# Attention and mixture of experts in one kernel: weight split, stored row layout, expert list and a GpSimd wait

## The diff under test

The split of w1 and w3 leaves the routing stage. In attention, the two matrices now come in 16 pieces of 352 columns (one expert's matrix each) through a ring of four; ScalarE rounds a piece and VectorE subtracts, four pieces before the router products at the start, and one at the end of group 0 in each of batches 0 to 11. w2 is loaded during batches 16 to 18. In the routing stage row `p * 64 + t` of the stored rows now holds token `t * 128 + p`, so that a store of 8 tiles writes 4160 contiguous bytes a partition; the pair lists are formed to match. The routing weights (share) are formed earlier on VectorE. The expert of each tile was a comparison over 136 x 8 values on all partitions with a reduction; now 128 x 8 values are compared twice, summed, and turned to one row by products with the identity. In the expert stage each gather waits for a further TensorE step (`front`), seven tiles back.

```diff
@@ attention
+        def pieces_at(b, g):
+            if b == FIRST:
+                return range(PIECE_RING) if g == GROUPS - 1 else ()
+            return (b + PIECE_RING,) if g == 0 and 0 <= b < PIECES - PIECE_RING else ()
...
+            def load_piece(c):
+                if c >= PIECE_RING:
+                    sp.wait_ge(piece_low, c - PIECE_RING + 1)
+                sp.dma_start(piece[:, c % PIECE_RING, :], (w1, w3)[c // E][:, piece_columns(c % E)]).then_inc(
+                    piece_landed[c % PIECE_RING], 16)
+            for c in range(PIECE_RING):
+                load_piece(c)
...
+                if b == -1:
+                    for c in range(PIECE_RING, 2 * PIECE_RING):
+                        load_piece(c)
+                if 0 <= b < PIECES - 2 * PIECE_RING:
+                    load_piece(b + 2 * PIECE_RING)
+                if W2_AT <= b < W2_AT + len(W2_PARTS):
...
+                    sp.dma_start(kept["w2"][0:m, i * E * D:(i + 1) * E * D], w2[c:c + m, :]).then_inc(w2_landed, 16)
@@ attention, ScalarE, end of a group
+                    for c in pieces_at(b, g):
+                        act.wait_ge(piece_landed[c % PIECE_RING], 16 * (c // PIECE_RING + 1))
+                        act.activation(kept["w_high"][:, piece_columns(c)], piece[:, c % PIECE_RING, :], ACT.Copy).then_inc(
+                            piece_high, 1)
@@ attention, VectorE, end of a group
+                    for c in pieces_at(b, g):
+                        dve.wait_ge(piece_high, c + 1)
+                        v.tensor_tensor(kept["w_low"][:, piece_columns(c)], piece[:, c % PIECE_RING, :],
+                                        kept["w_high"][:, piece_columns(c)].bitcast(F32), ALU.subtract).then_inc(
+                            piece_low, 1)
                 if b == FIRST:
                     router()
@@ routing, SyncE
-            for i, (w, landed) in enumerate(zip((w1, w3), raw_landed)):
-                sp.dma_start(w_raw[:, i * WIDE:(i + 1) * WIDE], w).then_inc(landed, 16)
...
-            rows = x1_rows.rearrange("(c t p) d -> c p t d", p=P, t=STORE)
+            rows = x1_rows.rearrange("(p t) d -> p t d", p=P)
             sp.wait_ge(weights_ready, 1)
             for c in range(tiles // STORE):
                 sp.wait_ge(scaled, c + 1)
-                sp.dma_start(rows[c], y_all[:, c * STORE:(c + 1) * STORE, :]).then_inc(x1_stored, 16)
+                at = slice(c * STORE, (c + 1) * STORE)
+                sp.dma_start(rows[:, at, :], y_all[:, at, :]).then_inc(x1_stored, 16)
@@ routing, ScalarE
-            for i, landed in enumerate(raw_landed):
-                act.wait_ge(landed, 16)
-                part = slice(i * WIDE, (i + 1) * WIDE)
-                act.activation(w_high[:, part], w_raw[:, part], ACT.Copy).then_inc(high_done, 1)
@@ routing, VectorE (the formulas of share moved up to here, unchanged)
+            for i, first in enumerate(sides_at):
+                last = v.tensor_scalar(passed[:, i, :], ends[:], -float(first), consts_at("partition"), ALU.add, ALU.is_le)
+            chain(last)
+            v.tensor_reduce(out=passed_sum[:], in_=passed[:], axis=AX.X, op=ALU.add).then_inc(passed_ready, 1)
...
-            for i in range(2):
-                dve.wait_ge(high_done, i + 1)
-                part = slice(i * WIDE, (i + 1) * WIDE)
-                v.tensor_tensor(w_low[:, part], w_raw[:, part], w_high[:, part].bitcast(F32), ALU.subtract)
-                take(turns - 2 + i)
-            chain(v.tensor_tensor(
-                ge_end[:], consts_at("iota")[:, 0:places].rearrange("p (i o) -> p i o", o=1).to_broadcast([P, places, E]),
-                ends[:].rearrange("p (o e) -> p o e", o=1).to_broadcast([P, places, E]), ALU.is_ge))
-            chain(v.tensor_reduce(out=expert_f[:], in_=ge_end[:], axis=AX.X, op=ALU.add))
-            v.tensor_scalar(expert_of[:], expert_f[:], E - 1.0, None, ALU.min)
+            take(turns - 2)
+            take(turns - 1)
+            dve.wait_ge(experts_listed, 1)
+            v.tensor_scalar(expert_of[0:1, :], ps_total[0:1, 0:places], E - 1.0, None, ALU.min)
...
-            chain(v.scalar_tensor_tensor(token[:], ps_keys[:, turns:turns + places], float(P), inside[:], ALU.mult,
-                                         ALU.add))
-            v.tensor_scalar(pairs[:, :, 0], token[:], -1.0, 0.0, ALU.add, ALU.max)
...
+            v.tensor_scalar(pairs[:, :, 0], at_row[:], -float(tiles), 0.0, ALU.add, ALU.max)
@@ routing, TensorE
+            pe.wait_ge(passed_ready, 1)
+            for i, first in enumerate(sides_at):
+                wide = min(P, places - first)
+                last = mm(ps_total[0:1, first:first + wide], passed_sum[:, i:i + 1], consts_at("ident")[:, 0:wide],
+                          start=True, stop=True)
+            last.then_inc(experts_listed, 1)
@@ experts, GpSimd
                 if s < n:
                     wait(pool, share_ready, s - ROWS_IN)
+                    front(pool, s - LEAD + BEHIND)
                     pool.indirect_dma_start(
                         out=xg[:, s % ROWS_IN, :], out_offset=None, in_=x1_rows,
```

More of the change, by code:

```diff
@@ L37, with attention @@
 Q_HIGH, K_LOW, Q_LOW, K_HIGH = range(4)
-def attention(nc, x, xt, wqkv, bqk, bv_columns, wo, wo_rows, bo, bo_columns, wg, cst, consts, kept, dense_rows):
+def attention(nc, x, xt, wqkv, bqk, bv_columns, wo, wo_rows, bo, bo_columns, wg, cst, consts, w1, w3, w2, kept,
+              dense_rows):
     y_all, mv_all, choice = kept["y"], kept["mv"], kept["choice"]
@@ L47, in attention @@
     FIRST, LAST = -3, n + 2
+    PIECES, PIECE_RING = 2 * E, 4
+    W2_PARTS = range(0, HIDDEN, P)
+    W2_AT = 16
     CHOSEN = 8
@@ L67, in attention @@
         averages = sb("averages", [P, P])
+        piece = sb("piece", [P, PIECE_RING, HIDDEN])
         bias_logits = sb("bias_logits", [P, E])
@@ L124, in attention @@
             sem, ("xb_ready", "y_ready", "stats_ready", "mv_ready", "y_kept"))
+        piece_landed = [sem(f"piece_landed{i}") for i in range(PIECE_RING)]
+        piece_high, piece_low, w2_landed = map(sem, ("piece_high", "piece_low", "w2_landed"))
         CHOICE_STEPS = 9
@@ L154, in turned_rows, with piece_columns @@
             return ps_o[0:2 * HEADS, L + k * P:L + (k + 1) * P]
+        def pieces_at(b, g):
+            if b == FIRST:
+                return range(PIECE_RING) if g == GROUPS - 1 else ()
+            return (b + PIECE_RING,) if g == 0 and 0 <= b < PIECES - PIECE_RING else ()
+        def piece_columns(c):
+            return slice(c * HIDDEN, (c + 1) * HIDDEN)
         FIRST_LOADS, CONST_LOADS = 2, 6
@@ L215, in _ @@
                     send_shift(b + 1, 3)
+                if b == -1:
[4 more added lines that the diff above has]
+                if W2_AT <= b < W2_AT + len(W2_PARTS):
+                    i, c = b - W2_AT, W2_PARTS[b - W2_AT]
+                    m = min(P, HIDDEN - c)
+                    sp.dma_start(kept["w2"][0:m, i * E * D:(i + 1) * E * D], w2[c:c + m, :]).then_inc(w2_landed, 16)
+            sp.wait_ge(w2_landed, 16 * len(W2_PARTS))
         @block.gpsimd
@@ L657, in _, with routing @@
                     router()
-def routing(nc, consts_at, w1, w3, w2, kept, x1_rows):
+def routing(nc, consts_at, kept, x1_rows):
     y_all, mv_all, choice = kept["y"], kept["mv"], kept["choice"]
@@ L712, in routing @@
         numbers_at, tiles_at = (sb(k, [P, turns, P], BF16) for k in ("numbers_at", "tiles_at"))
-        ge_end = sb("ge_end", [P, places, E])
-        expert_f = sb("expert_f", [P, places])
         second = kept["second"]
[L716 to L720, removed]
+        found, inside, empty, at_row, row = (
+            sb(k, [P, places]) for k in ("found", "inside", "empty", "at_row", "row"))
+        sides_at = range(0, places, P)
+        passed = sb("passed", [P, len(sides_at), E])
+        passed_sum = sb("passed_sum", [P, len(sides_at)])
         ps_behind = ctx.enter_context(nc.psum_tensor("ps_behind", [P, 512], F32))
@@ L734, in routing @@
             sem, ("located_ready", "listed", "numbers_taken", "tiles_taken", "marked_ready", "pairs_done"))
-        scaled, x1_stored, w2_landed, high_done = map(sem, ("scaled", "x1_stored", "w2_landed", "high_done"))
-        weights_ready = sem("weights_ready")
-        raw_landed = [sem(f"raw_landed{k}") for k in (1, 3)]
+        scaled, x1_stored, weights_ready = map(sem, ("scaled", "x1_stored", "weights_ready"))
+        passed_ready, experts_listed = sem("passed_ready"), sem("experts_listed")
         block = ctx.enter_context(nc.Block())
@@ L753, in _ @@
                 sp.wait_ge(scaled, c + 1)
-                sp.dma_start(rows[c], y_all[:, c * STORE:(c + 1) * STORE, :]).then_inc(x1_stored, 16)
+                at = slice(c * STORE, (c + 1) * STORE)
+                sp.dma_start(rows[:, at, :], y_all[:, at, :]).then_inc(x1_stored, 16)
             sp.wait_ge(x1_stored, 16 * (tiles // STORE))
-            sp.wait_ge(w2_landed, 16 * -(-HIDDEN // P))
         @block.gpsimd
```

(21 more changed lines are left out.)

## The program it belongs to

```python
def attn(x, qkv_w, qkv_b, out_w, out_b):
    q, k, v = split(x @ qkv_w.T + qkv_b)            # 16 heads of 8
    att = softmax(where(causal, q k^T / sqrt(8), -inf))
    return (att @ v) @ out_w.T + out_b

def moe(x, Wg, W1, W2, W3):                         # T = 8192, E = 8, TOPK = 2, H = 352
    w, idx = top_k(softmax(x @ Wg.T), 2)
    w = w / (w.sum(-1) + 1e-20)
    cw = zeros((T, E)).at[arange(T)[:, None], idx].add(w)
    h = silu(einsum('td,ehd->teh', x, W1)) * einsum('td,ehd->teh', x, W3)
    return einsum('te,ted->td', cw, einsum('teh,edh->ted', h, W2))

x = layernorm(x + attn(x))
x = layernorm(x + moe(x))
```

## Where the time went without the edit

| | us |
|---|---|
| median of 3 runs | 890.82 (889.78 to 891.43) |
| the profiled execution, its own time | 890.93 |
| its span in the trace | 889.2 |
| attention, to the last choice of experts | 0 to 446.5 |
| routing | 446.8 to 490.6 |
| experts, first gather to last scatter | 491.5 to 842.7 |
| results read back, added, normed, stored | 842.7 to 889.2 |
| busy: PE / DVE / ACT / POOL | 766.1 / 584.0 / 488.7 / 552.1 |
| ACT copy of one weight matrix (2816 columns), L778 | 2.55 |
| POOL scatter of one tile (L1104), mean | 0.986 |
| PE, one expert tile at full clock, start to start | 2.07 |

### One profiled run, no edit

How to read it: one execution, slowest core, us unless ns; L and a number is a source line. 1 busy time by engine, 2 the same in 40 slices (tenths; PEclk the granted TensorE clock), 3 DMA queues, 4 the chain that set the end, 5 groups by cost and what they waited for, 6 DMA issues and landing times. The chain is left out here.

```text
span 889.2 us, 22539 instructions
## 1 busy us (share of the span) xinstructions
PE 766.1 (86%) x7658; PEld 574.0 (65%) x7658; DVE 584.0 (66%) x1478; ACT 488.7 (55%) x1150; POOL 552.1 (62%) x719
## 2 busy tenths in 40 slices
PE   5899999999999999998724699797998797989786
PEld 3556666666666666655412599797987796988732
DVE  4678888888888888885299465554555454555455
ACT  1277777777777777777385243333343332333347
POOL 6146556666566665666420677777777777777643
PEclk9999999999999999999556699989899998999989
DMA  5244344444343434430059111112212111112188
GB/s 180 92 133 147 124 136 139 129 146 136 126 141 125 151 121 137 143 119 16 1 209 178 40 52 55 52 53 54 52 52 55 51 53 54 51 53 54 50 290 277
DMA packets 71596, 93.98 MB, mean 106 GB/s; under 512 B 10336, under 2 KB 50016, under 8 KB 71232
## 3 DMA queue, kind: packets, MB, share of 16 engines
q1 hardware_dynamic: 62640, 74.21, 26.5%
q0 software_dynamic: 8704, 17.98, 7.7%
q10 hardware_dynamic: 144, 0.35, 0.1%
HBM read 56.26 MB, written 34.14 MB: 102 GB/s over the span
## 5 line engine op out<-in xcount | busy, mean ns | idle before, releaser
L378 DVE TENSOR_REDUCE neg_max<-ps_s 128x6 f32<-128x768 f32 x256 | 240.9, 951 | 39.8 <-PE ps_s L565 31.9
L242 POOL TENSOR_SCALAR_AFFINE_SELECT probs<-probs 128x512 f32<-128x512 f32 x256 | 162.3, 634 | 157.4 <-ACT probs L313 156.8
L313 ACT ACTIVATE probs<-ps_st 128x768 f32<-128x768 f32 x256 | 207.5, 811 | 67.1 <-PE ps_st L579 66.3
L1097 POOL DMA_INDIRECT xg<-x_rows,pairs x136 | 131.6, 968 | 79.8 <-POOLq L680 38.6
L1123 ACT ACTIVATE act_a<-ps_a 128x352 f32<-128x352 f32 x136 | 63.2, 465 | 210.1 <-PE ps_xy L1237 206.9
L1104 POOL DMA_INDIRECT picked_rows<-rows_out,pairs x136 | 134.1, 986 | 44.3 <-issue 35.4
L1161 DVE TENSOR_TENSOR x_low<-ps_xy,x_high 128x128 fp32r<-128x128 f32 x136 | 39.7, 292 | 162.5 <-ACT x_high L1131 162.4
L559 PE MATMUL ps_s<-dense 32*128 32x256 f32 (+1 forms) x1024 | 117.9, 307 | 16.2 <-ACT probs L313 9.7
L559 PEld LDWEIGHTS ps_s<-dense 32*128 32x128 f32 x1024 | 81.3, 191 | 76.5 <-issue 61.2
L579 PE MATMUL ps_st<-dense 32*128 32x256 f32 (+1 forms) x1024 | 116.2, 305 | 2.7 <-ACT probs L313 2.6
L1232 PE MATMUL ps_xy<-w_sb,h_t 128*128 (+1 forms) x816 | 117.3, 282 | 0.0
(11 more groups left out here) (182 smaller groups left out, 1354.9 us busy)
## 6 DMA issues: line engine op xcount, KB each, us to landing
dense_rows<-split SPq DMA_DIRECT2D x32, 512.0 KB, 2.7
dense<-dense_rows SPq DMA_DIRECT2D x64, 256.0 KB
dense<-dense_rows SPq DMA_DIRECT2D x64, 128.0 KB
pick<-picked_rows SPq DMA_DIRECT2D x16, 512.0 KB, 6.1
x_rows<-y_all SPq DMA_DIRECT2D x8, 520.0 KB, 7.2
xt_sb<-xt SPq DMA_DIRECT2D x32, 128.0 KB, 2.2
x_sb<-x SPq DMA_DIRECT2D x32, 128.0 KB, 2.4
out<-normal SPq DMA_DIRECT2D x16, 256.0 KB
```

What stands on the lines that cost most here:

```text
L242: last = pool.affine_select(out=part, in_=part, compare_op=ALU.is_ge, fill=0.0, base=0, pattern=[[0, 2 * BLOCKS], [1, P]], channel_multipl ...
L313: act.activation(probs[:, g, 2 * half:2 * half + 2, 0:L + P], ps_st[:, :, 0:L + P], ACT.Exp, scale=float(HEAD_DIM) ** -0.5).then_inc(exp_d ...
L378: v.tensor_reduce(out=neg_max[:, h * GROUP + j:h * GROUP + j + 2, :], in_=ps_s[:, j:j + 2, 0:L + P].rearrange("p b (c t) -> p b c t", t=P) ...
L1097: pool.indirect_dma_start(out=xg[:, s % ROWS_IN, :], out_offset=None, in_=x1_rows, in_offset=bass.IndirectOffsetOnAxis(ap=pairs[:, s, 0:1] ...
```

## Expected

Tight rows between ScalarE, VectorE and TensorE were taken to bound attention, VectorE most of routing, GpSimd the expert stage. Terms +6.5 + 1.5 - 6.0 + 0.7 = +2.7 us gave 893.5 us, likely between 886 and 902.

## On the chip

The kernel needs nearly the same time, 0.35% more.

| | before | changed |
|---|---|---|
| median of 29 runs, us | 889.5 (886.67 to 892.67) | 892.99 (889.89 to 895.83) |
| ratio, 95% interval | | 1.0035 (1.0024 to 1.0045) |
| span of the profiled execution, us | 889.2 | 892.2 |

The account below looks back on a forecast made before the run.

Parts of the forecast that it names:

- Batches: Attention: each piece adds 0.55 us a batch on TensorE's path, over 12 batches, +6.5 us.
- The start: Start of attention: the first four pieces stand ahead of the router step, +1.5 us.
- Routing: Routing stage: 8.5 us of VectorE's work goes, but the last list and store limit the gain, -6.0 us.
- The further wait of GpSimd: Expert stage: bites only while the pipeline fills, one gather moving behind the first scatter's wait, +0.7 us.
- The other side: Attention and start: ScalarE and VectorE absorb all pieces in idle time, only routing's gain stays, about 885.5 us; no chance given.
- the two large terms: Attention's 12 batches, +6.5 us for the pieces, and the routing stage, -6.0 us for work that leaves it.

## Looking back

### Why the prediction was right

The forecast was 893.5 us, slower by 2.7 than the 890.82 us known then; measured were 892.99 us and a ratio of 1.0035, slower by 3.1 us. The main cause of the slower time is that the split of the weights, moved from the routing stage into attention, lengthened batches by 0.59 us each (12.28 to 12.87 us). Ten of the twelve batches concerned lost 5.79 us by the trace, so near 7 us in all, where the split's leaving the routing stage was worth less than 4 us. With ScalarE's copy alone moved behind the group's first exponential a batch took 12.28 us again and the ratio was 0.9973 (0.9957 to 0.9989); with the split alone put back in the routing stage it was 0.9994 (0.9983 to 1.0005).

- **Batches, forecast 0.55 us each and 6.5 us in all.** Measured 0.59 us. The two ways were the forecast ones: the copy pushes the next exponential (0.31 us for TensorE), and VectorE waits for the copy ahead of the row maximum, so that the parts reach TensorE late (0.28 us). What the forecast did not separate is whose slot matters. With the copy moved and VectorE's subtraction left in place nothing was lost; with the subtraction moved as well nothing more was won.
- **The start, forecast 1.5 us, from four pieces ahead of the router step.** The first exponential came 1.39 us later (37.27 us against 35.88), but only a part is the router step. With that step put ahead of the first pieces it came at 36.82 us, 0.55 us sooner than in the one trace with the step behind them and TensorE at the same clock (37.37). The other 0.94 us stayed. They are gone when no piece is loaded or split in attention (35.92 us), and the rows put them down to the transfers: with four pieces loaded ahead, the first batch's dense loads, which wait until its rows are in DRAM, were issued at 12.93 us against 11.91. The forecast had the size; that this term also holds a delay of the transfers it did not see.
- **Routing, forecast 6.0 us gained of 8.5 us of work removed.** Measured 5.64 (44.77 to 39.13). As forecast, VectorE waits for ScalarE's last lists (0.36 and 1.08 us), and the last store lands after VectorE is done. Of the 5.64, the split is 3.67 (42.80 with it, 39.13 without) and all the rest, the expert list by products and the larger packets among it, 1.97.
- **The further wait of GpSimd, forecast 0.7 us because one gather would move behind the first scatter's wait.** This did not happen: 13 gathers go ahead of the first scatter with the wait as without it. The gathers do wait, by up to 0.8 us beyond the usual 0.30, but out of the 2.34 us that GpSimd idled ahead of the first scatter before. First gather to first scatter is 18.32 and 18.34 us in two traces without the wait and 17.91 to 18.91 in five with it. Without it the kernel took 890.78 us at a ratio of 1.0022 (1.0007 to 1.0038), which overlaps the changed kernel's 1.0035 (1.0024 to 1.0045), so no cost of it is shown.
- **The other side, that the engines absorb the pieces in idle time in all batches and at the start: 885.5 us, 5.3 us faster.** This did not happen here. With the copy in the right slot the batches did absorb them, and the kernel took 886.06 us, by its ratio 2.4 us faster than before, and not 5.3: the loss at the start stayed. Idle time was there in all batches, 0.64 us of ScalarE between two exponentials of group 0; the change put the copy behind the second, where the split of the next queries already filled the gap.

Terms read from rows: 12 x 0.59 + 1.39 - 5.64 = +2.8 us, beside 3.1 measured. The forecast's +2.7 holds 0.7 us for GpSimd's wait that no run shows, and 0.6 us less for the batches and 0.4 us more for the routing gain than measured, which cancel that: the mechanisms of the two large terms were right, the nearness of the sum is partly luck. The traces' own difference is 3.0 us but holds two steps at changes of the clock that go against each other, up to +2.25 us near the start and -1.77 us at the end of attention, and its agreement is partly luck as well.

### What to carry to other kernels

When work is moved under a pipeline that passes between three engines, look not for an engine with idle time in the mean but for the gap in which that engine waits, and put each part right behind the instruction after which the gap opens; the same 0.49 us copy cost 0.59 us a batch behind one exponential and nothing behind the other. A part that a second engine has to wait for can cost in two ways, here 0.31 us on its own engine's path and 0.28 us on the other's, so place the producer first. A wait that is added ahead of a longer one may only take time out of that one, as GpSimd's did. And before a difference in one trace is put to a change, see whether the same stretch differs between kernels that are alike there.

### What the runs showed of the hardware that was not expected

The moment at which TensorE reached its full clock in the first batch moved by 5 us between kernels whose attention is the same there: the first mask products of 0.39 us start at 47.3 us in the kernel before and at 52.4 us with the split put back. In the changed kernel's trace the clock rose, fell and rose again, with mask products of 0.39 us from 41.7 to 44.8, 0.60 at 47.0 and 49.1, and 0.39 again from 53.3; its windows of time, with the granted clock as the third number from the end (0.50 is 1.2 GHz, 1.00 is 2.4):

```profile
35.00:40.00 5.00, 4.53 (x30) 2.80 (x29) 3.37 (x4) 1.62 (x2) 1.00 (x3) 0.50 0.66 219
40.00:45.00 5.00, 3.53 (x33) 1.87 (x32) 3.36 (x6) 2.87 (x6) 1.75 (x3) 0.83 0.36 112
45.00:50.00 5.00, 4.28 (x32) 2.61 (x34) 2.88 (x7) 3.16 (x7) 1.49 (x3) 0.51 0.49 160
50.00:55.00 5.00, 4.31 (x63) 2.44 (x56) 2.62 (x3) 2.14 (x5) 1.90 (x3) 0.81 0.66 209
55.00:60.00 5.00, 4.75 (x69) 2.79 (x68) 4.00 (x6) 4.03 (x8) 1.90 (x3) 1.00 0.01 5
```

For the kernel before, the same windows read 1.00 throughout, though its mask products take the 0.61 us of the low clock until 45.5 us: early in a span the products' own length is the better witness. At the end of attention, the stretch from the turned heads of batch 29 to the start of routing took 28.71 us in the kernel before, 26.94 in the changed kernel and 24.90 to 27.85 in six others whose code is the same there. From 5 to 15 us into that stretch the granted clock was 0.50 in the kernel before; in the changed kernel it was 1.00 for the first five of these ten us and 0.52 for the others, and in the kernel with the copy moved, whose stretch is the shortest, 0.94 and 0.72. These two places moved the time by up to 2 and nearly 4 us between single traces, as much as the change itself. The Trainium skill, page "TensorE: Matmul & The Clock Gate", section "Part 1: The HAM clock gate", says that the point of the rise differs from run to run, by 0.5 us either way in a dense stream of products; the traces agree that it moves, but here by 5 us, 47.3 and 52.4 us in two kernels alike up to there, so its spread does not hold for such a start.

The store of 8 tiles took 3.0 us to land with 4160 contiguous bytes a partition, against 7.2 us in rows of 520 bytes. Without the split's loads ahead of it the queue was also emptier, but with them put back it still took 2.6 us: here the layout is what counts. In the kernel before, too, those loads had ended 5 us ahead of the first store.
